# The alignment stage of a decoder kernel: row flags and path on other engines, distance and path rows moved block by block

## The edit

The comparisons for the flags are made for each slot on VectorE (two operations on 32 columns per slot) in place of pieces of four slots. Their product (`dg`) is computed by GpSimd in chunks of eight slots, 256 columns, but for the last. The thresholds are three bf16 matmuls that add up in a PSUM bank, with ScalarE adding 2 on the way out; GpSimd multiplies by the row mask. GpSimd also computes the path, four operations on each piece of eight slots, but for the last three slots. The large value for the first block comes from a 33rd row of the shift matmul in place of ScalarE's bias. The distances are computed in column parts of 128 and 384. The first eight blocks' distances go straight from SBUF to SBUF, one transfer for each block and batch item, issued by SyncE and ScalarE; only the other eight pass through DRAM. At the end the first four blocks' path rows go directly, and the other twelve through DRAM. GpSimd clears D and the padding. Both passes are in one block of the program where there were two.

The diff, cut; of the lines that it takes away, which stand in the kernel above, "..." is left:

```diff
--- before.py
+++ after.py
...
@@ -504,186 +504,308 @@
...
+        NEAR, FAR = 8, 4
+        HALVES = (slice(0, P), slice(P, S))
+        DW, PW = S - NEAR * W, S - FAR * W
         rows = T + 2 * PAD
...
+        scr_d = [nc.dram_tensor(f"scratch_dist{b}", (rows, DW), F32, kind="Internal").ap() for b in range(B)]
+        scr_p = [nc.dram_tensor(f"scratch_path{b}", (rows, PW), F32, kind="Internal").ap() for b in range(B)]
...
+        s = g.sem_set("dtw", "nsq ctx2 dd d2 zero stored D0 D1 D2 D3 D4 D5 q R edge Redge init isn dg dgs dge "
+                             "ths th ok last zy m P pn0 pn1")
+        LAST = 101
+        CHUNKS = [(lo, lo + 8) for lo in range(0, 96, 8)] + [(96, LAST), (LAST, SLOTS)]
+        NCH = len(CHUNKS)
+        TH = [(max(lo - LAG, 0), hi - LAG) for lo, hi in CHUNKS[:-1]] + [(LAST - LAG, SLOTS)]
+        MASKED = sum(1 for lo, hi in TH[:-1] if hi > T)
+        PATHS = [(99, SLOTS)] + [(lo, lo + 8) for lo in range(91, 2, -8)] + [(0, 3)]
+        psE, psD, psG, psT = g.ps[0:3], g.ps[3:5], g.ps[5], g.ps[6:8]
...
+        def block_rows(t, k, b):
+            p = b * BLK + BLK - 1 - k
+            return t[p:p + 1, LAG * k:LAG * k + T]
+        def skewed(scr, width, n, lo, hi):
+            return bass.AP(tensor=scr.tensor, offset=scr.offset + W * (n - 1) + width * lo,
+                           ap=[[LAG * width - W, n], [width, hi - lo], [1, W]])
...
         with nc.Block() as block:
+            @block.gpsimd
+            def _(pool):
+                def diagonal(c):
+                    lo, hi = CHUNKS[c]
+                    pool.wait_ge(s.isn, c + 1)
+                    nc.gpsimd.tensor_tensor(dg[:, lo:hi, 0:W], isq[:, lo:hi], isn[:, lo:hi], ALU.mult
+                                            ).then_inc(s.dg, 1)
+                def real_rows(c):
+                    lo, hi = max(TH[c][0], T), TH[c][1]
+                    pool.wait_ge(s.th, c + 1)
+                    nc.gpsimd.tensor_tensor(th[:, lo:hi], th[:, lo:hi], row_ok(lo, hi), ALU.mult).then_inc(s.ok, 1)
+                def on_path(n):
+                    lo, hi = PATHS[n]
+                    pool.wait_ge(s.R, 2 * SLOTS - lo)
+                    pool.wait_ge(s.Redge, 2 * (SLOTS - LAG) - lo)
+                    nc.gpsimd.tensor_tensor(z[:, lo:hi], I[:, lo + 1:hi + 1, 1:], I[:, lo:hi, 1:], ALU.subtract
+                                            ).then_inc(s.zy, 1)
+                    nc.gpsimd.tensor_tensor(y[:, lo:hi], I[:, lo + 1:hi + 1, 0:W], I[:, lo:hi, 1:], ALU.subtract
+                                            ).then_inc(s.zy, 1)
+                    pool.wait_ge(s.zy, 2 * n + 1)
+                    nc.gpsimd.tensor_tensor(z[:, lo:hi], dg[:, lo:hi, 1:], z[:, lo:hi], ALU.mult).then_inc(s.m, 1)
+                    pool.wait_ge(s.zy, 2 * n + 2)
+                    pool.wait_ge(s.m, n + 1)
+                    nc.gpsimd.tensor_tensor(path[:, lo:hi], y[:, lo:hi], z[:, lo:hi], ALU.subtract).then_inc(s.P, 1)
+                nc.gpsimd.memset(zero[:], 0.0)
+                nc.gpsimd.memset(D[:], 0.0).then_inc(s.zero, 1)
+                for c in range(NCH - 1):
+                    diagonal(c)
+                    if c and TH[c - 1][1] > T:
+                        real_rows(c - 1)
+                real_rows(NCH - 2)
+                for n in range(len(PATHS) - 1):
+                    on_path(n)
...
             @block.scalar
...
+                def theta(c):
+                    lo, hi = TH[c]
+                    act.wait_ge(s.ths, c + 1)
+                    nc.scalar.activation(th[:, lo:hi], theta_psum(c), ACT.Identity, bias=two[:]).then_inc(s.th, 1)
+                for c in HALVES:
+                    nc.scalar.activation(nsq[:, :, c], g.nT[:, :, c], ACT.Square).then_inc(s.nsq, 1)
                 nc.scalar.preload_act_table(ACT.Sqrt)
...
+                for n, c in enumerate(HALVES):
+                    act.wait_ge(s.d2, (n + 1) * B)
+                    nc.scalar.activation(dist[:, :, c], d2[:, :, c], ACT.Sqrt).then_inc(s.nsq, 1)
+                act.wait_ge(s.nsq, 4)
+                for b in range(B):
+                    act.dma_start(scr_d[b][PAD:PAD + T, :], dist[:, b, NEAR * W:]).then_inc(s.stored, 16)
+                act.wait_ge(s.zero, 1)
+                for k in (4, 5):
+                    for b in range(B):
+                        act.dma_start(block_rows(D, k, b), dist[:, b, k * W:(k + 1) * W]).then_inc(s.D3, 16)
+                act.wait_ge(s.init, 1)
                 for t in range(SLOTS - LAG):
...
+                    for c in range(NCH - 2):
+                        if t == CHUNKS[c][1] + 5:
+                            diag_edge(c)
+                        if t == CHUNKS[c][1] + 8:
+                            theta(c)
                     act.wait_ge(s.edge, t + 1)
...
+                    nc.scalar.activation(R[0:32, t + LAG + 1, 0:1], edge_psum(t), ACT.Identity
+                                         ).then_inc(s.Redge, 1)
...
+                        theta(c)
+                diag_edge(NCH - 2)
+                diag_edge(NCH - 1)
+                theta(NCH - 2)
+                for k, t in enumerate(range(SLOTS - 1, LAG - 1, -1)):
+                    act.wait_ge(s.edge, SLOTS - LAG + k + 1)
+                    nc.scalar.activation(I[:, t - LAG, W:W + 1], edge_psum(t), ACT.Identity
+                                         ).then_inc(s.Redge, 1)
...
             @block.tensor
...
+                    lo, hi = CHUNKS[c]
                     pe.wait_ge(s.dg, c + 1)
+                    if c:
+                        pe.wait_ge(s.dge, c)
+                    nc.tensor.matmul(psG[0:32, lo:hi], shl[:], dg[:, lo:hi, 0], start=True, stop=True
+                                     ).then_inc(s.dgs, 1)
+                def theta_sum(c):
+                    lo, hi = TH[c]
+                    pe.wait_ge(s.dge, c + 1)
                     if c >= 2:
...
+                        pe.wait_ge(s.th, c - 1)
+                    nc.tensor.matmul(theta_psum(c), by_right[:], dg[:, lo:hi, 1:], start=True, stop=False)
+                    nc.tensor.matmul(theta_psum(c), by_left[:], isn[:, lo:hi], start=False, stop=False)
+                    nc.tensor.matmul(theta_psum(c), by_diag[:], dg[:, lo:hi, 0:W], start=False, stop=True
...
                 pe.wait_ge(s.ctx2, 1)
...
+                for n, c in enumerate(HALVES):
+                    for b in range(B):
+                        nc.tensor.matmul(dist_psum(b, n), ctx2[:, b * T:(b + 1) * T], g.nT[:, b, c], start=True, stop=False)
+                        pe.wait_ge(s.nsq, n + 1)
+                        nc.tensor.matmul(dist_psum(b, n), g.C("one")[:, 0:T], nsq[:, b, c], start=False, stop=True
+                                         ).then_inc(s.dd, 1)
+                pe.wait_ge(s.init, 1)
                 for t in range(SLOTS - LAG):
...
+                    for c in range(NCH - 2):
+                        if t == CHUNKS[c][1] + 4:
+                            diag_shift(c)
+                        if t == CHUNKS[c][1] + 7:
+                            theta_sum(c)
                     pe.wait_ge(s.R, t + 1)
...
+                    nc.tensor.matmul(edge_psum(t), g.C("shift_r")[0:33, 0:32], R[:, t + 1, W:W + 1],
                                      start=True, stop=True).then_inc(s.edge, 1)
...
+                diag_shift(NCH - 2)
+                diag_shift(NCH - 1)
+                theta_sum(NCH - 2)
+                for k, t in enumerate(range(SLOTS - 1, LAG - 1, -1)):
+                    pe.wait_ge(s.R, SLOTS + k + 1)
+                    nc.tensor.matmul(edge_psum(t), shl[:], I[:, t, 0:1], start=True, stop=True
+                                     ).then_inc(s.edge, 1)
+                for c, ps, landed, n in ((slice(FAR * W, S), psD, s.pn0, B), (slice(0, FAR * W), psE, s.pn1, FAR * B)):
+                    pe.wait_ge(landed, 16 * n)
+                    for b in range(B):
+                        nc.tensor.matmul(ps[b][:, c], g.ctx[:, b], pn[:, b, c], start=True, stop=True).then_inc(s.dd, 1)
...
             @block.vector
             def _(dve):
...
+                def diag_le_up(t):
+                    nc.vector.tensor_tensor(isq[:, t], R[0:32, t, 0:W], R[0:32, t, 1:], ALU.is_le)
+                def not_left(t):
+                    i = nc.vector.tensor_tensor(isn[:, t], q[:, t], R[0:32, t + 1, 0:W], ALU.is_le)
+                    if t + 1 in [hi for lo, hi in CHUNKS]:
+                        i.then_inc(s.isn, 1)
+                def last_chunk():
+                    lo, hi = CHUNKS[-1]
+                    dve.wait_ge(s.isn, NCH)
+                    dve.wait_ge(s.dg, NCH - 1)
                     nc.vector.tensor_tensor(dg[:, lo:hi, 0:W], isq[:, lo:hi], isn[:, lo:hi], ALU.mult
...
+                nc.vector.memset(R[32:33, :, W:], BIG)
+                nc.vector.memset(R[0:32, 0, :], BIG)
+                nc.vector.memset(R[0:32, 1:LAG + 1, 0:1], BIG).then_inc(s.init, 1)
+                dve.wait_ge(s.ctx2, B + 1)
```

(137 more changed lines are left out.)

188 lines of the change are left out of this document (35 added, 153 removed).

## The computation

```python
def _dtw_cost(D):                    # D = distances, 77 x 512
    row0 = jnp.cumsum(D[0])
    def row_step(prev_row, d_row):
        first = d_row[0] + prev_row[0]
        def col_step(left, inp):
            d_ij, up, diag = inp
            r = d_ij + jnp.minimum(jnp.minimum(up, left), diag)
            return (r, r)
        _, rest = lax.scan(col_step, first, (d_row[1:], prev_row[1:], prev_row[:-1]))
        row = jnp.concatenate([first[None], rest])
        return (row, row)
    _, rows = lax.scan(row_step, row0, D[1:])
    return jnp.concatenate([row0[None], rows], axis=0)
...
def _align_one(small, large):
    D = _pairwise_euclidean(small, large)
    R = _dtw_cost(D)
    i_idx, j_idx, valid = _backtrack(R, T_small, T_large)   # argmin of diagonal, up, left, from the last cell
    contrib = small[i_idx] * valid[:, None].astype(small.dtype)
    return jnp.zeros((T_large, d), dtype=small.dtype).at[j_idx].add(contrib)
...
x = x + _L0_attn_ref(_layernorm(x, axis=-1), ...)            # 8 blocks
x = x + _L0_xattn_ref(ctx_1024, _layernorm(x, axis=-1))      # the alignment, for both of the batch
x = x + _L0_ffn_ref(...)
x = x + _L1_attn_ref(...)
x = x + _L1_xattn_ref(...)
x = x + _L1_ffn_ref(...)
```

## The kernel as it stood

| | |
|---|---|
| median of three runs | 836.47 us |
| the profiled execution's span | 830.3 us |
| PE, DVE, ACT, POOL busy over the span | 76%, 75%, 55%, 10% |
| start of the alignment stage to its first slot | 305.0 to 319.5 us |
| forward pass | 319.5 to 385.2 us |
| between the passes | 385.2 to 388.6 us |
| backward pass | 388.6 to 452.5 us |
| end of the stage | 452.5 to 463.6 us |

### Profiler output for the unedited kernel

How to read it: one execution, slowest core, us unless ns; L and a number is a source line. 1 busy time by engine, 2 the same in 40 slices (tenths; PEclk the granted TensorE clock), 3 DMA queues, 4 the chain that set the end, 5 groups by cost and what they waited for, 6 DMA issues and landing times. The chain is left out here.

```text
span 830.3 us, 9974 instructions
## 1 busy us (share of the span) xinstructions
PE 629.1 (76%) x2711; PEld 381.9 (46%) x2711; DVE 620.8 (75%) x1660; ACT 460.1 (55%) x1084; POOL 81.3 (10%) x68
## 2 busy tenths in 40 slices
PE   4798899899889863443332735899999999999666
PEld 2365555556555522332111311556666666666332
DVE  1687788778778436999997186598889888888257
ACT  3578777787877543443222210556655565565365
POOL 0000000000000000000000000133333333332000
PEclk9799999999999875555555566999999999999899
DMA  5001101001010003000000000000000000001000
GB/s 205 0 2 38 39 0 38 4 34 38 0 39 1 0 12 38 1 1 1 2 11 11 16 1 0 0 1 1 0 0 0 0 0 0 0 2 45 2 2 25
DMA packets 12553, 12.64 MB, mean 15 GB/s; under 512 B 7475, under 2 KB 10701, under 8 KB 12393
## 3 DMA queue, kind: packets, MB, share of 16 engines
q1 hardware_dynamic: 12329, 11.70, 5.0%
q10 hardware_dynamic: 192, 0.58, 0.2%
HBM read 10.23 MB, written 1.98 MB: 15 GB/s over the span
## 5 line engine op out<-in xcount | busy, mean ns | idle before, releaser
L1095 ACT ACTIVATE at_prob<-banks,at_bias 128x512 f32<-128x512 f32 x128 | 86.8, 683 | 92.9 <-DVE at_bias L1180 92.9
L1052 PEld LDWEIGHTS banks<-at_pT,at_vd 128*32 128x32 f32 x1024 | 109.2, 110 | 24.8 <-issue 23.5
L1037 PE MATMUL banks<-at_kc,at_QT 128*128 128x512 f32 x256 | 118.4, 605 | 1.5 <-DVE at_V L1203 1.5
L1052 PE MATMUL banks<-at_pT,at_vd 128*32 128x128 f32 x1024 | 117.8, 273 | 1.0 <-DVE at_pT L1184 1.0
L1139 POOL TENSOR_TENSOR at_kc<-at_kc,at_kl 128x512 f32<-128x512 f32 x32 | 40.5, 1267 | 632.5 <-DVE at_kc L1168 632.5
L1184 DVE STREAM_TRANSPOSE at_pT<-at_prob 128x1024 f32<-128x1024 f32 x64 | 79.3, 1240 | 14.0 <-ACT at_prob L1095 14.0
L1176 DVE TENSOR_REDUCE at_mx<-banks 128x2 f32<-128x1024 f32 x64 | 78.2, 1221 | 4.9 <-PE banks L1037 2.8
L1037 PEld LDWEIGHTS banks<-at_kc,at_QT 128*128 128x128 f32 x256 | 46.0, 189 | 53.7 <-issue 47.9
L334 PE MATMUL banks<-l_x,l_params 128*128 128x512 f32 x128 | 60.6, 618 | 2.8 <-DVE l_x L484 2.8
L341 PE MATMUL banks<-l_h,l_params 128*128 128x256 f32 x256 | 58.9, 383 | 0.0
L593 PE MATMUL banks<-dtw_R,consts 32*32 32x1 f32 x210 | 27.5, 198 | 36.6 <-DVE dtw_R L670 36.4
(11 more groups left out here) (240 smaller groups left out, 1167.4 us busy)
## 6 DMA issues: line engine op xcount, KB each, us to landing
l_params<-in_l SPq DMA_DIRECT2D x8, 774.5 KB, 4.4
params<-in_params SPq DMA_DIRECT2D x1, 1473.5 KB, 11.6
consts<-in_consts ACTq DMA_DIRECT2D x1, 550.0 KB, 4.7
x_rows<-in_x SPq DMA_DIRECT2D x1, 512.0 KB, 5.6
out<-out_rows SPq DMA_DIRECT2D x2, 256.0 KB, 2.5
scratch_heads<-at_oh SPq DMA_DIRECT2D x8, 56.0 KB
at_oT<-scratch_heads SPq DMA_DIRECT2D x1, 448.0 KB
dtw_D<-scratch_dist SPq DMA_DIRECT2D x2, 174.0 KB, 5.2
```

What stands on the lines that cost most here:

```text
L1037: nc.tensor.matmul(psS[p][:, c], QT[:, k % B, q0:q0 + P], kc[:, k % BODY], start=True, stop=True).then_inc(s.S, 1)
L1052: m = nc.tensor.matmul(psO[k % 2][0:G4 * DH, 0:P], vd[:, k % 2, r], pT[:, k % 2, :, r * Q32:(r + 1) * Q32], start=(r == 0), stop=(r == NR ...
L1095: nc.scalar.activation(prob[:, p, c], psS[p][:, c], ACT.Exp, bias=bias[:, p, c:c + 1], scale=float(SCALE), accum_out=sums[:, bass.ds(col, ...
```

## On the chip

The edit cost 1.7% of the run time.

The kernel became slower: 848.01 us median of four runs (846.43 to 852.8) against 835.62 us for the kernel before on the same chip, ratio 1.0171, 95% interval 1.0126 to 1.0215. The prediction's likeliest outcome was a faster kernel, and its range of times holds the measured one. The profiled execution has a span of 844.4 us (before: 830.3 us, 14.1 us less).

The account below looks back on a forecast made before the run. The prediction took the stage as a serial chain on VectorE (addition and scan, 0.51 us bare) and summed 836.5 - 6 - 9 - 1 - 5 - 0.5, about 815 us, with friction 819; 8 times in 10 between 808 and 850.

Parts of the forecast that it names:

- Backward, all side work leaves VectorE: 0.51 to 0.52, 9 us less: Backward pass of the alignment stage: without side work on VectorE a slot takes 0.51 to 0.52 us, 9 us less.
- strongest rival: Both passes: GpSimd operations delay VectorE's chain 0.5 us each, 33 us come back, about 848 us; slower by over 1%: 0.30.
- the statement of the skill that it cited: VectorE instructions with two SBUF inputs contend with GpSimd instructions reading SBUF; cited for the rival, given no size.
- Forward, "9 us less": Forward pass: two small operations per slot replace five per four slots and fit the scan's gaps; 0.53 us a slot.
- what the prediction gave back for them: Forward pass: 3 us given back because three threshold matmuls, once per eight slots, queue ahead of an edge matmul.
- The start: Stage start: with a 128-column first half and direct block transfers the first slot could come about 5 us earlier.
- Between the passes: Between forward and backward pass, 3.4 us before: about 1 us goes.
- At the end: Stage end, 11.1 us before: eight more DMA issues eat the shorter path's gain; 0.5 us taken off in the sum.
- The prediction's remark that no row before has such operations side by side: Trace before: no row has a two-SBUF-input VectorE instruction beside a GpSimd one reading SBUF, so contention stayed unsettled.

## Looking back

### Why the prediction was wrong

**The main cause.** The alignment stage became 14.5 us longer above all because GpSimd's path operations, which read and write SBUF, hold up VectorE's additions and scans, the serial chain of the stage: 14.9 us in the backward pass. With these four operations per eight slots cut to one column in 32 (most of the path left out), the kernel went from 848.0 us (1.7% over the kernel before) to 833.5 us (level with it); with the waits in front of each scan in their old order as well, to 819.6 us. With the whole path computed, but by VectorE, and the old order of waits, it took 820.1 us, 1.5% under the kernel before, where the old order with the path on GpSimd took 840.6 us, 0.9% over it. The changed kernel's rows show the hold directly, as longer operations (least, median and greatest ns of the backward pass's additions and scans):

```profile
L787 DVE TENSOR_TENSOR dtw_X<-dtw_I x107: 161/164/664, 387.5 to 463.3; 32x32 bf16<-32x32 bf16 x107
L791 DVE TENSOR_TENSOR_SCAN dtw_I<-dtw_X,dtw_I,dtw_theta x107: 271/275/748, 387.7 to 463.6; 32x32 bf16<-32x32 bf16 x107
```

The longest addition took 0.66 us and the longest scan 0.75 us, against medians of 0.16 and 0.28. This is what the Trainium skill's "SBUF — State Buffer" says under "Who interferes with whom": a VectorE instruction with two SBUF inputs contends with a GpSimd instruction that reads SBUF, and not with one that only writes it. The traces agree on both halves, the second by a clearing of 2.94 us that GpSimd made in another run, beside which the scans kept their 0.27 us.

**The step that failed: "Backward, all side work leaves VectorE: 0.51 to 0.52, 9 us less".** What it took off was right: with the path narrowed to one column in 32 and the old order of waits, the pass took 54.1 us, 9.3 us under the 63.4 of the kernel before. The step put the moved work at nothing on GpSimd, and there it cost 16.6 us. With the order of two waits, which no term had either, at 5.1 us, the sum is the measured one: 63.4 - 9.3 + 16.6 + 5.1 = 75.8 us. VectorE's operations went from 344 to 214 and their busy time rose from 59.4 to 61.7 us. The prediction named this hold as its strongest rival, with 848 us, and gave a slower kernel 0.30; the statement of the skill that it cited and did not let settle the case was the one that decided.

**The rival's 848 us was partly luck.** It took 66 operations at 0.5 us, 33 us. Measured, 52 path operations cost 14.9 to 16.6 us, about 0.3 us each. The changed kernel's rows say why it is not 0.66 us, their whole length: the VectorE operation starts 0.14 to 0.25 us into the GpSimd operation and ends 0.03 to 0.09 us behind it, taking 0.51 to 0.55 us in place of 0.27 or 0.16, so it loses 0.24 to 0.39 us. In the forward pass a slot beside a GpSimd product took 0.92 us or a little more in place of 0.59, eleven times, and 1.36 us once, where the row mask came as well: some 4.4 us. That is some 20 us and not 33; the order of the waits, which the rival did not have, cost another 11.3 us in the two passes and so made up most of the difference.

**What no term had: the order of two waits.** The forward slot was put at 0.53 us and the backward one at 0.51 to 0.52; away from GpSimd they took 0.59 and 0.575 us. The change waits for the edge first and for the operation just issued second, and a scan of the backward pass then starts 0.27 us behind its addition and not 0.20, though the edge had been copied at least 0.37 us before. With the order put back the two passes took 11.3 us less and the kernel was 0.9% over the kernel before in place of 1.7% (840.6 and 848.0 us); the kernel before with the waits reversed took 3.9 us more. That the two lines trade places can be seen in the diff, but the trace before could not price it. Why the order matters no trace shows.

**Forward, "9 us less".** The pass took 6.6 us more. With the old order of waits it takes 65.5 us, as before (65.1), and most slots do take 0.52 us, near the predicted 0.53. Two things eat most of the 9 us. At the start it is 4 us: the third slot's scan waits 3.0 us for ScalarE, which is issuing transfers, and the step had no term for that. And twelve slots take 0.92 us, 4.8 us in all. In them two causes meet: ScalarE's edge copy comes late behind the three threshold matmuls, which alone would let the scan start 0.26 us late (an estimate from one such slot of that run: 345.35 in place of 345.09), and beside GpSimd's product the scan takes 0.41 us in place of 0.27. By that estimate the matmuls make some 3 us of the 4.8, which is what the prediction gave back for them. No run leaves out GpSimd's products, so this split is not shown.

**The start was right.** The first slot came 5.1 us earlier, as predicted (about 5). But the early start ran into the transfers of the next blocks: issues of one block each take 0.76 us and more, and with the old order of waits, issuing them all from SyncE made the forward pass 3.8 us longer than with ScalarE's share.

**Between the passes** 0.7 us was gained (predicted 1). **At the end** 1.4 us was lost where 0.5 was to be gained: eight transfers of block rows take 6.47 us to issue, as SyncE's rows of the changed kernel show, and GpSimd's last path piece ends after the last scan has begun.

```profile
L842 SPq DMA_DIRECT2D dtw_path_rows<-dtw_path x8: 759/760/827, 466.7 to 472.4; - x8
L838 SPq DMA_DIRECT2D dtw_path_rows<-scratch_path x2: 293/324/354, 465.9 to 466.3; - x2
```

The prediction gave these issues no price. They take 0.76 us each, where the kernel before took 0.37 us (median) to issue a store of the path.

### What to carry to other kernels

Before side work is moved from VectorE to GpSimd, ask what it will cost there, and whether it can be made cheap where it is. A GpSimd operation with SBUF inputs beside VectorE operations with two SBUF inputs held the chain for 0.3 us each, 16.6 us in all. On VectorE the path cost 9.3 us as five operations per four slots, three of them between an addition and its scan, and 2.6 us as four, all but one behind the scan. A hold does not show as a wait, it shows as operations of the same shape that became longer, so compare the maximum with the median in the view by tile. In a loop of hundreds of steps look at the order of the waits in front of the critical instruction: here it was cheaper to wait for the operation just issued first, and for what has long been done last.

### What the runs showed of the hardware

The order of two waits moved a VectorE scan's start from 0.20 to 0.27 us behind the addition ahead of it, in three pairs of kernels that differ in this alone; in the changed kernel's backward pass the edge had been copied at least 0.37 us before.

In the backward pass the VectorE operation that a GpSimd operation held ended 0.03 to 0.09 us behind it. One such hold stands in the trace of the kernel before as well, in an attention layer, and in every other run's: an operation of 0.23 us took 1.17 us once, and ended at 540.32, 0.03 us behind GpSimd's.

```profile
539.02 1.27 POOL L1142 TENSOR_TENSOR at_vd<-at_V,consts 128x512 f32<-128x512 f32 x1
539.15 1.17 DVE L1180 TENSOR_SCALAR at_bias<-at_mb,params 128x2 f32<-128x2 f32 x1
```

The prediction's remark that no row before has such operations side by side is right for two SBUF inputs, but how a hold looks could be seen there: a greatest time (1.17 us) far above the median (0.23) of the same operation.

GpSimd's clearing of 32x3424 elements at the start of the stage, which only writes, did hold up VectorE's short casts and scalings from SBUF to SBUF, operations of 32x32 elements; in the changed kernel:

```profile
304.47 3.04 POOL L594 MEMSET dtw_D<- 32x3424 f32 x1
...
305.02 2.52 DVE L744 CAST dtw_shift_l<-consts 32x32 bf16<-32x32 f32 x1
305.11 2.46 DVE L746 TENSOR_SCALAR dtw_by_right<-consts 32x32 bf16<-32x32 f32 x1
```

The cast ended at 307.54 with the clearing (307.51); in the kernel before it took 0.16 us. The same section of the Trainium skill's "SBUF — State Buffer" names copy, cast and tensor_scalar as operations that can enter a mode with both ports, in which VectorE contends with GpSimd; the trace agrees, here with a GpSimd operation that only writes. Here it delayed VectorE's set-up, and with it the first distances, to 308.1 us; no run shows what this cost the stage.

On SyncE a transfer from one partition to 77 partitions within SBUF took 0.76 us to issue, against 0.29 to 0.35 us for one from DRAM to the same 77 partitions.
